# A twelve-head graph attention layer: the rectified block is written to PSUM, and the destination row is added there by a bf16 product

### Which function is being tuned?

```python
z = (x @ W).reshape(N, 12, 64)              # N = 1250 nodes, 20000 edges
el = sum(z * attn_l, -1); er = sum(z * attn_r, -1)
e = leaky_relu(el[src] + er[dst], 0.2)
m = segment_max(e, dst)
ex = exp(e - m[dst])
denom = segment_sum(ex, dst)
out = segment_sum((ex / denom[dst])[:, :, None] * z[src], dst) + z + bias
out = elu(out)
```

### Which lines change?

ScalarE writes the rectified block straight to the block's place in PSUM. TensorE adds the row r to it there, by an accumulating bf16 product of a matrix of ones (128 rows) with 128 rows of which three hold the row's exact split in bf16 parts and the others zero. GpSimd makes the split, and DMA carries it through memory to the three rows, once for a head. This is done in all 20 blocks of a head (in the first head, in those not built by VectorE); VectorE's additions, the row spread over the partitions and the float32 product are gone. Four products at the start of a layer open PSUM's banks for accumulation. ScalarE and TensorE go by pairs of blocks: exponentials of a pair, then the rectified blocks of the next pair. The transposes of the sums go to banks 0 and 2, whose sums they replace, and of the two rows that were turned with r only r itself is turned.

```diff
+        row_ones = sb("row_ones", [128, P], BF16)
+        row_parts = [sb(f"row_parts{u}", [128, N], BF16) for u in range(2)]
...
+        r_parts = dram("r_parts", (12, 3, N), BF16)
...
-            def lay_r2(h, u, i, first, more):
-
-                e.wait_ge(L.rt_sb, L.since["rt_sb"] + h + 1)
+            def lay_row(h, u):
+
+                e.wait_ge(L.parted, L.since["parted"] + h + 1)
                 apart(e)
-                e.dma_start(r_rows[h, T:2 * T, :], L.rt[u][T:2 * T, :]).then_inc(L.r_out[u], 16)
-                e.wait_ge(L.r_out[u], L.since["r_out"][u] + 16 * (i + 1))
+                e.dma_start(r_parts[h, :, :].rearrange("w (t p) -> t w p", p=P), L.rp[u]).then_inc(L.r_out[u], 16)
+                if h + 2 < L.H:
+                    load_el(h + 2, u)
+                e.wait_ge(L.r_out[u], L.since["r_out"][u] + 16 * (h // 2 + 1))
                 apart(e)
-                if not isinstance(i, int) or i > 0:
-                    e.wait_ge(L.added, L.since["added"] + ADDS * (h - 1) + MORE)
+                if h >= 2:
+                    e.wait_ge(L.joined, L.since["joined"] + joined_before(h - 1))
                     apart(e)
-                if not first:
-                    e.dma_start(L.rb2[u], over(r_rows[h, T:2 * T, :].rearrange("t p -> (t p)"))).then_inc(L.rb2_in[u], 16)
-                for half in range(2):
-                    if not first:
-                        e.wait_ge(L.t_ready, L.since["t_ready"] + TURNS * (h - 1) + TURNS // 2 * (half + 1) - MORE
-                                  - (LAST_MORE // 2 * (half + 1) if isinstance(h, int) and h > LAST_HEADS else 0))
-                        apart(e)
-                    for v in range(3):
-                        e.dma_start(L.r2[half][P:P + 1, v, :],
-                                    r_rows[h, T + half * HT:T + (half + 1) * HT, :].rearrange("(o t) p -> o (t p)", o=1)
-                                    ).then_inc(L.r2_in[half], 16)
-                    if half == 0 and more:
-                        load_el(h + 2, u)
+                e.dma_start(row_parts[u][0:3, :], r_parts[h, :, :]).then_inc(L.r2_in[u], 16)
...
+                for h in range(2, L.H):
+                    e.wait_ge(L.relued, L.since["relued"] + joined_before(h - 1))
                     apart(e)
-                    load_er(h, u)
-                    lay_r2(h, u, i, False, more)
-                with e.Fori(1, L.H // 2 - 1) as i:
-                    for u in range(2):
-                        rows_of(2 * i + u, u, i, True)
-                for u in range(2):
-                    rows_of(L.H - 2 + u, u, L.H // 2 - 1, False)
+                    load_er(h, h % 2)
+                    lay_row(h, h % 2)
...
+        def part_rows(e, L):
+
+            for h in range(L.H):
+                rt, rp = L.rt[h % 2][0:T, :], L.rp[h % 2]
+                e.wait_ge(L.rt_sb, L.since["rt_sb"] + h + 1)
+                if h >= 2:
+                    e.wait_ge(L.r_out[h % 2], L.since["r_out"][h % 2] + 16 * (h // 2))
+                    apart(e)
+                e.tensor_copy(rp[:, 0, :], rt).then_inc(row_step, 1)
+                e.wait_ge(row_step, rows_done(L, h, 1))
+                e.tensor_tensor(L.rest, rt, rp[:, 0, :], ALU.subtract).then_inc(row_step, 1)
+                e.wait_ge(row_step, rows_done(L, h, 2))
+                e.tensor_copy(rp[:, 1, :], L.rest).then_inc(row_step, 1)
+                e.wait_ge(row_step, rows_done(L, h, 3))
+                e.tensor_tensor(rp[:, 2, :], L.rest, rp[:, 1, :], ALU.subtract).then_inc(L.parted, 1)
...
+            e.memset(row_ones[:, :], 1.0)
+            e.memset(row_parts[0][:, :], 0.0)
+            e.memset(row_parts[1][:, :], 0.0).then_inc(row_padded, 1)
...
+                if L.batched:
+                    e.transpose(banks[TURN_BANK][0:T, 0:P], small[0:P, 64 + u * 2 * T + T:64 + (u + 1) * 2 * T], ident[0:P, 0:P]).then_inc(L.rt_ready, 1)
+                    return
...
-            def exponents(h, j):
-
-                half, s = j // T, j % T
-                if s == (FIRST_BLOCK if h == 0 and half == 0 else 0):
-                    e.wait_ge(L.r2_in[half], L.since["r2_in"][half] + 48 * (h + 1))
-                e.wait_ge(L.relued, L.since["relued"] + heads_before(h, 2 * T, 2 * T - len(FIRST_LEAN)) + j - of_lean(h, j) + 1)
-                e.wait_ge(L.e_ready, L.since["e_ready"] + 2 * T * h + j + 1)
+            def open_blocks():
+
+                e.wait_ge(row_padded, 1)
+                e.wait_ge(L.row1_sb, L.since["row1_sb"] + 1)
+                e.wait_ge(L.row2_sb, L.since["row2_sb"] + 1)
+                for bank in range(4, 8):
+                    ins = e.matmul(banks[bank][0:P, :], row_ones[:, :], row_ones[:, 0:1].to_broadcast([128, 512]), start=True, stop=True)
+                ins.then_inc(L.opened, 1)
+
+            def join_row(h, j):
+
+                half, u = j // T, h % 2
+                if j == (FIRST_BLOCK if h == 0 else 0):
+                    e.wait_ge(L.r2_in[u], L.since["r2_in"][u] + 16 * (h // 2 + 1))
+                e.wait_ge(L.relued, L.since["relued"] + joined_before(h) + j - of_lean(h, j) + 1)
                 o = block_exponents(j)
                 for at, to in ((0, CUT), (CUT, HALF)):
-                    ins = e.matmul(o[:, at:to], spread[:, :], L.r2[half][:, s % 3, at:to], start=True, stop=True)
-                ins.then_inc(L.t_ready, 1)
+                    ins = e.matmul(o[:, at:to], row_ones[:, :], row_parts[u][:, half * HALF + at:half * HALF + to], start=False, stop=True,
+                                   skip_group_check=True)
+                ins.then_inc(L.joined, 1)
 
             def sum_block(h, half, s):
 
                 if s == 0 and h > 0:
-                    e.wait_ge(L.sums_sb, L.since["sums_sb"] + 2 * (h - 1) + half + 1)
+                    e.wait_ge(L.out_done, L.since["out_done"] + 2 + 2 * (h - 1) + half + 1)
+                if s == 0 and half == 1 and h < L.H - 1:
...
             def batched_head(h, u, first, last):
-                for j in range(2 * T):
-                    if not vector_block(h, j):
-                        if h > 0 and j == REUSE_AT:
-                            e.wait_ge(L.out_done, L.since["out_done"] + 2 + 2 * h)
-                        if h == 0 and j == TURN_FIRST + 2:
-                            e.wait_ge(L.rt_sb, L.since["rt_sb"] + 2)
-                        if h > 0 and j == REUSE_AT and not last:
-                            e.wait_ge(L.rt_sb, L.since["rt_sb"] + h + 2)
-                        if j == 1 and h > 0:
-                            e.wait_ge(L.out_done, L.since["out_done"] + 2 + 2 * h - 1)
-                        exponents(h, j)
-                    if j % T == BACK_AT and (j > T or not first):
-                        e.wait_ge(L.e_ready, L.since["e_ready"] + 2 + 2 * T * h + j - 1)
-                        if j > T:
-                            turn_back(h, 0)
-                        else:
-                            turn_back(h - 1, 1)
-                    if j == (TURN_FIRST if first else TURN_EARLY) and not last:
-                        e.wait_ge(L.e_ready, L.since["e_ready"] + 2 + 2 * T * h + j - 1)
+                for p in range(T):
+                    for j in (2 * p, 2 * p + 1):
+                        if not lean_block(h, j):
+                            join_row(h, j)
+                    for j in (2 * p, 2 * p + 1):
+                        if j >= BEHIND:
+                            sum_block(h, (j - BEHIND) // T, (j - BEHIND) % T)
+                        elif not first:
+                            sum_block(h - 1, 1, T + j - BEHIND)
+                    if p == BACK_AT and not first:
+                        turn_back(h - 1, 1)
+                    if p == HT + BACK_AT:
+                        turn_back(h, 0)
+                    if p == (TURN_FIRST if first else TURN_EARLY) and not last:
                         turn_r(h + 1, 1 - u)
...
+                open_blocks()
...
-                e.activation(L.r2[half][0:P, s % 3, :], L.erb[u][:, half * HALF:(half + 1) * HALF], ACT.Relu,
+                if not isinstance(h, int) or h > 0 or j >= 2:
+                    e.wait_ge(L.e_ready, L.since["e_ready"] + 2 + 2 * T * h + j - 1)
+                apart(e)
+                e.activation(block_exponents(j), L.erb[u][:, half * HALF:(half + 1) * HALF], ACT.Relu,
                              bias=L.el8[:, s, bass.ds(h, 1)], scale=1.0 - SLOPE).then_inc(L.relued, 1)
...
             def exponentials(h, j):
                 half, s = j // T, j % T
-                if vector_block(h, j):
-                    e.wait_ge(L.added, L.since["added"] + heads_before(h, ADDS, ADDS + MORE) + moved_before(h) + of_vector(h, j) + 1)
+                if lean_block(h, j):
+                    e.wait_ge(L.added, L.since["added"] + of_lean(h, j) + 1)
                     src = L.ex[j % 4]
                 else:
```

(212 more changed lines are left out.)

4 lines of the change are left out of this document (removed).

### Where does the old version spend its time?

One profiled execution on the slowest core, in us unless ns is written; L12 is line 12 of the kernel. 1 busy time (PEld: TensorE's weight loads), 2 busy tenths in 40 slices (PEclk: granted clock), 3 DMA queues, 4 the chain that ended last, 5 costly groups with the idle time before them and its releaser, 6 DMA issues.

```text
span 3118.0 us, 39171 instructions
## 1 busy us (share of the span) xinstructions
PE 2821.6 (90%) x11837; PEld 1862.8 (60%) x11838; DVE 1921.3 (62%) x3759; ACT 1149.0 (37%) x1901; POOL 152.4 (5%) x217
## 2 busy tenths in 40 slices
PE   6996999998879999898968879979999899896996
PEld 4664566665546666565656634458888556565775
DVE  6888999986799999747431143577644233633111
ACT  1213788884258888722013311122111121201111
POOL 0000000000000000000001220000000000000332
PEclk9998999999889999999979989989999999997998
DMA  3000111101011111100135631112222210023655
GB/s 98 20 15 34 49 55 56 53 33 45 6 58 55 56 49 44 59 1 27 63 128 203 208 108 64 50 72 72 74 84 76 95 40 27 28 96 129 187 117 136
DMA packets 77396, 223.74 MB, mean 72 GB/s; under 512 B 11163, under 2 KB 23909, under 8 KB 74771
## 3 DMA queue, kind: packets, MB, share of 16 engines
q1 hardware_dynamic: 54373, 153.66, 13.6%
q0 software_dynamic: 15200, 49.29, 6.1%
q10 hardware_dynamic: 7700, 19.20, 1.8%
HBM read 170.43 MB, written 54.43 MB: 72 GB/s over the span
## 4 chain that ended last, share of the span: by engine, by line
PE 40%; DVE 5%; DMA 5%; issue 2%; ACT 1%; POOL 0%; ACTq 0%; SPq 0%; DVEq 0%; POOLq 0%
PE psum L1290 16%; PE psum L1126 11%; PE psum L1447 4%; PE psum L1456 4%; PE psum L1257 2%; DVE arena L1910 1%; DMA xn_rows<-arena 1%; DMA arena<-xn_rows,arena 1%; DVE arena L2056 1%; PE psum L1382 1%; DMA arena<-raw 1%; PE psum L1416 1%; DMA arena<-y_rows,arena 1%; DMA arena<-in_L_w 0%; DMA y_rows<-arena 0%
## 5 line engine op out<-in xcount | busy, mean ns | idle before, releaser
L1126 PE MATMUL psum<-arena 128*125 128x384 f32 (+1 forms) x1776 | 640.1, 518 | 4.4 <-ACT arena L1537 4.1
L1319 PE MATMUL psum<-arena 125*65 125x313 f32 (+1 forms) x1920 | 573.3, 430 | 17.2 <-DVE arena L2044 11.1
L1290 PE MATMUL psum<-arena 125*125 125x256 f32 (+3 forms) x2040 | 512.6, 412 | 4.8 <-DVE arena L2119 4.2
L1126 PEld LDWEIGHTS psum<-arena 128*125 128x125 f32 x1776 | 331.0, 189 | 282.5 <-issue 112.1
L1290 PEld LDWEIGHTS psum<-arena 125*125 125x125 f32 x2040 | 382.9, 189 | 124.4 <-DVE arena L2119 4.5
L1319 PEld LDWEIGHTS psum<-arena 125*65 125x65 f32 x1920 | 261.5, 138 | 238.8 <-issue 18.1
L2069 DVE SCALAR_TENSOR_TENSOR arena<-arena,edge_counts 125x625 f32<-125x625 f32 x480 | 380.9, 803 | 28.1 <-ACT arena L1649 28.1
L1310 PE MATMUL psum<-arena,spread 126*125 126x313 f32 x1240 | 380.6, 428 | 2.9 <-ACT arena L1649 1.5
L1636 ACT ACTIVATE arena<-arena,el 125x625 f32<-125x625 f32 x464 | 374.3, 807 | 0.0
L2000 DVE CUSTOM_DVE_ANT_0 arena<-arena,no_edge_bias 125x1250 bf16<-125x1250 f32 x250 | 363.1, 1452 | 0.6
L1310 PEld LDWEIGHTS psum<-arena,spread 126*125 126x125 f32 x1240 | 233.0, 188 | 117.9 <-issue 5.8
(11 more groups left out here) (233 smaller groups left out, 2659.5 us busy)
## 6 DMA issues: line engine op xcount, KB each, us to landing
arena<-el_rows SPq DMA_DIRECT2D x49, 610.4 KB
arena<-in_L_ffn_W SPq DMA_DIRECT2D x16, 1152.0 KB, 8.6
arena<-r_rows SPq DMA_DIRECT2D x22, 610.4 KB
arena<-in_L_w SPq DMA_DIRECT2D x16, 768.0 KB, 6.3
raw<-arena POOLq DMA_DIRECT2D x38, 250.0 KB, 2.8
y_rows<-arena SPq DMA_DIRECT2D x23, 384.0 KB, 2.6
arena<-raw SPq DMA_DIRECT2D x8, 1000.0 KB
arena<-in_x SPq DMA_DIRECT2D x20, 375.0 KB
```

Source lines behind the costliest of these rows:

```text
L1126: ins = e.matmul(bank[0:P, 0:w], L.xt[u][:, k, :], L.w_sb[:, k, at:at + w], start=(k == 0), stop=(k == L.KT - 1))
L1290: ins = e.matmul(banks[2 + 2 * (j % 2) + c][0:P, 0:w], Ph[half][:, s, d * P:(d + 1) * P], (L.zh[u] if L.spill else L.z)[:, s, at:at + w], ...
L1319: ins = e.matmul(o, L.z[:, s, h, :], Ph[half][:, s, at:to], start=(s == 0), stop=(s == T - 1))
```

### How fast was the old version?

| what | value |
|---|---|
| time, median of 3 runs | 3114.25 us |
| span of the profiled execution | 3118.0 us |
| PE, busy | 2821.6 us (90%) |
| DVE, busy | 1921.3 us (62%) |
| ACT, busy | 1149.0 us (37%) |
| PE, product that adds the row (L1310), 1240 records | 380.6 us busy |
| PE, sums of the heads (L1319), 1920 records | 573.3 us busy |
| DVE, weights (L2069), 480 | 380.9 us busy |
| DVE, maxima (L2000), 250 | 363.1 us busy |

### What was expected?

TensorE was taken to bound the twelve-head layers, with VectorE close behind and setting the pace afterwards. Savings of 38 us, about 1 us for each of the last two heads and 2 us made 42 a layer, 84 in all: 3030 us, range 3005 to 3066.

### Faster or slower?

Change in run time: -3.2%.

The kernel after takes 3013.32 us (median of 4 runs, 3010.98 to 3015.57) against 3113.39 us before: a ratio of 0.9676, with a 95% interval of 0.9662 to 0.9689, or 100 us less.

The account below looks back on a forecast made before the run.

Parts of the forecast that it names:

- TensorE as the bound before, VectorE as the next: Twelve-head layers: TensorE busy all 305 us from 345 to 650 us, VectorE 297.81; after the change VectorE sets the pace.
- 31.6 us of VectorE's work: VectorE's 35.9 us a head lose 4.3 us with six additions; at 97.6% busy 32.3 us, with new waits 32.6.
- the sum: Both twelve-head layers: 42 us saved in each, 84 us in all, giving 3030 us.
- The price of a bf16 product: TensorE, 40 products a head: at most 0.25 us each, a head at most 32.8 us; half that gives about 28.
- The handshake in one bank: ScalarE's exponentials each wait 0.6 us for TensorE's product: head 42 us, kernel about 3220 us; chance of slower overall 0.05.
- The clock: TensorE, no longer full, may be granted less clock in stretches, leaving half the gain; called likelier than the handshake loss.
- Heads 1 to 9: In each twelve-head layer these heads save 4.2 us each, 38 us.
- The last two heads: Heads without maxima, 31 us each on a full TensorE, ScalarE 28 us; about 1 us saved in each.
- The first head: First head of each twelve-head layer, bound by VectorE, saves 2 us.

### Why was the prediction right, and which of its terms were off?

**The main cause.** Two engines were nearly full in the twelve-head layers before, TensorE with 36.98 us of work in a head of 36.98 us and VectorE a microsecond behind, and the change took work from both. Cutting VectorE's six additions of a head to 8 columns alone left the head at 36.98 us; cutting TensorE's float32 product to 64 columns alone gave 35.98 us; both together gave 32.14 us. In the changed kernel VectorE is busy 98.1% of the time and a head takes 32.36 us, 4.6 us less. Over the sixteen of 24 heads where it was read so, this makes 74.1 us of the 98.5 that the two layers gave, and of the 100 us from 3113.39 to 3013.32 us.

**TensorE as the bound before, VectorE as the next.** Right. The forecast of 31.6 us of VectorE's work and a head of 32.3 to 32.6 us met 31.8 us busy in one head of 32.48 us, and a mean of 32.36. (31.6 us at 97.6% busy is 32.4 and not 32.3, a slip that the sum does not use.)

**The price of a bf16 product.** The forecast bounded it by a float32 pass of 0.25 us and took half of that as likely. With each bf16 product issued twice, eight in a row took 0.135 us each. The old float32 product took two records, 0.525 us, since four of them fill 1.05 us of the kernel before:

```profile
292.95 1.22 PE L1310 MATMUL psum<-arena,spread 126*125 126x313 f32 x4
294.00 2.27 PE L1319 MATMUL psum<-arena 125*65 125x313 f32 x8
```

TensorE's need came to about 27.9 us (28 forecast), since the 5.4 us of the 40 second products of a head made it only 0.9 us longer and TensorE full. "FP8 and Floating Point Precision" of the Trainium skill, "TensorE Precision Notes", counts four passes through the array for a true float32 product; the ratio of the two measured times, 3.9, agrees.

**The handshake in one bank.** The way to lose was to be an exponential that waits 0.6 us for TensorE's product, and a head of 42 us. That wait did not come: ScalarE's waits for the product fell from 38.9 us in 250 us to 3.6. With the pairs undone they were not there either, and the cost was another one, which the forecast did not name: the rectified block waited for the exponential that still read its banks, 15.7 us in 250. A block then cost ScalarE 1.63 us in the mean, a head 33.9 us, and the kernel 3049.65 us. The pairs hide this wait. The pairs are worth about 36 of the 100 us in this design (0.9791 less 0.9676 of 3113 us), though not in the old one, where the rectified block goes to SBUF: with both loads cut there, single blocks reached 32.14 us.

**The clock.** The forecast allowed for less clock on a TensorE that is no longer full. It did not come: 1.00 in the full heads, 0.948 over the program against 0.950.

**Terms that were mis-sized.** The sum said 84 us, and 100 came. Heads 1 to 9 were to save 38 us a layer and saved 39.5 and 39.7, but not evenly: heads 1 to 8 gave 4.6 us each in place of 4.2, because the old head is 36.98 us and not 36.8 and the new one 32.36 and not 32.6, and head 9 gave 2.5. The last two heads were to save about 2 us a layer and saved 5.0: their length before was read as 31 us from a window that began in another head, and was 32.76 us for the first of them. It took 30.33 us in the changed kernel, with ScalarE busy for 29.57 of them. The first head was to save 2 us and saved 5.5 and 3.9: the forecast counted VectorE's work and left out that TensorE's products for the second half's rows, which before stood between the start and the first exponential, are no longer there. From the start of the products for the first half's rows to the first weights it was 12.9 us before and 9.9 after in the first layer, 11.4 and 7.9 in the second; the other 2.5 and 0.4 us stay open. The changed kernel has a wait of its own near there: TensorE stood 7.4 us (10.2 in the second layer) until the split row had come through memory, while VectorE went on with maxima.

### What carries over to other kernels?

When two engines are within some per cent of full, price a change by the work it leaves on each, not by what it takes from one: here 3.3 us of VectorE's work a head taken off alone were worth nothing, TensorE's product cut alone was worth 1 us, and both together 4.8. Where two engines hand a PSUM bank back and forth, let the one that both reads and refills it take two reads and then two refills, so that no instruction waits for the end of the one just ahead of it; undone, this cost 36 us here. A float32 product that only adds a row to data that another engine can write to PSUM itself can be a bf16 product of the row's exact split, at a quarter of the time (0.135 us against 0.525 here).

### What did the runs show of the hardware that was not expected?

GpSimd's split of a row into three bf16 parts takes 10 partitions of 125 elements, and it still slows both engines where it meets a VectorE operation with two inputs from SBUF. Timeline of the kernel after:

```profile
407.57 1.46 DVE L2007 CUSTOM_DVE_ANT_0 arena<-arena,no_edge_bias 125x1250 bf16<-125x1250 f32 x1
407.64 1.67 POOL L900 TENSOR_TENSOR arena<-arena 10x125 bf16<-10x125 f32 x1
...
408.95 1.74 DVE L2076 SCALAR_TENSOR_TENSOR arena<-arena,edge_counts 125x625 f32<-125x625 f32 x2
...
473.75 1.82 DVE L2076 SCALAR_TENSOR_TENSOR arena<-arena,edge_counts 125x625 f32<-125x625 f32 x2
474.05 0.87 POOL L900 TENSOR_TENSOR arena<-arena 10x125 bf16<-10x125 f32 x1
```

GpSimd's last step took 1.67 us at 407 us and 0.87 at 474. Both times it ended 0.28 us after the end of the VectorE operation in which it had begun: 409.31 behind the maxima that ended at 409.03, 474.91 behind weights that ended at 474.63. The weights of VectorE that came due meanwhile took 1.02 us in place of 0.80, so that the pairs show 1.74 and 1.82 us where a pair mostly shows 1.52. The additions of 320 columns (L2102, two SBUF inputs) took 594 ns in the mean against 489 before, and the weights 815 against 802. "SBUF — State Buffer" of the Trainium skill, "SBUF: two separate sides", has an operation of VectorE with two SBUF inputs and one of GpSimd that reads SBUF lock each other out of a shared pair of ports for the whole instruction; the trace agrees, by the 0.28 us above. From these means, 20 x 13 ns and 2 x 105 ns, 0.5 us a head went there by estimate; a kernel without the split was not run.

ScalarE's rectified block took 782 ns into PSUM where it took 806 into SBUF. "ScalarE: Activation LUTs" of the Trainium skill, "Step-by-step: what each stage is for", calls PSUM the destination of lower latency for ScalarE; the trace agrees. It gained no time: where nothing was waited for, what followed on ScalarE started 0.71 us after the rectified block's start in both kernels.

The four products that open the banks at the start of a layer go with a rule of "PSUM — Partial Sum Buffer" of the Trainium skill, "The four PSUM rules": a write of ScalarE doesn't set the bit that makes a later product add to what is there, a product does. No run here left them out.
